# Edge counts of a graph kernel: ranges of five targets with one tile each, one-hots of two ranges by one comparison

### What does this kernel compute?

```python
e = ei_all[idx_i] + ej_all[idx_j]
e = jnp.where(e > 0, e, LEAKY_SLOPE * e)
alpha = _segment_softmax(e.astype(jnp.float32), idx_j, n)
msgs = alpha[:, None] * x[idx_j]
out = jax.ops.segment_sum(msgs, idx_i, num_segments=n)
return jax.nn.relu(out)
```

### What was edited?

A range has five targets in place of eight, and one tile of edges in place of two; ranges are laid out for each half block of 64 targets, 13 for a half, so a block has 26 ranges. The keys and low parts are kept as bf16. Two ranges form a pair, with one comparison of two tensors for both key one-hots (2x245) and one for both low-part one-hots (2x128): the row of numbers is repeated for the ranges, and each key is repeated along its row. The two products of a pair go side by side into one PSUM bank, and one copy takes both. A half block has six pairs and one single range; groups take three and four of these in turn. The lists are five gathers of 128 edges for each partition in place of three of 256, both for targets and for sources, after five in place of three that find the starts; the first node of a range and of the next one now come from a row of thresholds through TensorE.

```diff
-WN = 8
-WPB = P // WN
+WN = 5
+HALFB = P // 2
+WPH = -(-HALFB // WN)
+WPB = 2 * WPH
+UPB = 2 * (-(-WPH // 2))
...
-        KEYT = LIST[:, 0:2 * LW]
-        LOWT = LIST[:, 2 * LW:4 * LW]
-        at = 4 * LW
-        HOTK = LIST[:, at:at + 2 * SPAN].bitcast(BF).rearrange("p (q t c) -> p q t c", q=2, t=2)
-        at += 2 * SPAN
+        KEYT = LIST[:, 0:LW // 2].bitcast(BF)
+        LOWT = LIST[:, LW // 2:LW].bitcast(BF)
+        at = LW
+        HOTK = LIST[:, at:at + 2 * (SPAN + 1)].bitcast(BF).rearrange("p (q t c) -> p q t c", q=2, t=2)[:, :, :, 0:SPAN]
+        at += 2 * (SPAN + 1)
         HOTL = LIST[:, at:at + 2 * P].bitcast(BF).rearrange("p (q t c) -> p q t c", q=2, t=2)
         at += 2 * P
-        SPANS = LIST[:, at:at + SPAN // 2].bitcast(BF)
-        at += SPAN // 2
+        SPANS = LIST[:, at:at + (SPAN + 1) // 2].bitcast(BF)[:, 0:SPAN]
+        at += (SPAN + 1) // 2
         LOWS = LIST[:, at:at + P // 2].bitcast(BF)
...
+            UNITS = (((0, 1), (2,)), ((3, 4), (5, 6)))
+
+            def pair_number(d, b, j):
+                return d * UPB + b // 2 * (UPB // 2) + j
+
+            def parity(b, j):
+                return (b // 2 * (UPB // 2) + j) % 2
+
+            def members(j):
+                return range(min(2, WPH - 2 * j))
...
-                ck.step(v.tensor_copy(KEY, DSTI[:, :, 0:2 * P]))
-                ck.step(v.tensor_tensor(KEY, KEY, per(NODEW[:], 2 * P), ALU.subtract))
-                v.tensor_scalar(MORE, KEY, float(WN), 4096.0, ALU.is_ge, ALU.mult)
+                ck.step(v.tensor_copy(KEY, DSTI[:, :, 0:P]))
+                ck.step(v.tensor_tensor(MORE, KEY, per(NEXTW[:], P), ALU.is_ge))
+                v.tensor_scalar(MORE, MORE, 4096.0, None, ALU.mult)
+                ck.step(v.tensor_tensor(KEY, KEY, per(NODEW[:], P), ALU.subtract))
                 ck.step(v.scalar_tensor_tensor(KEY, HIF, float(WN), KEY, ALU.mult, ALU.add))
                 ck.step(v.scalar_tensor_tensor(KEY, KEY, -float(SPAN // 2), MORE, ALU.add, ALU.add))
                 dve.sem_inc(keys_ready, 1)
...
             def make_hot(dve, d, b, js):
-                keys = dve.snap(d * (2 * WPB) + b * 8, min_val=0, max_val=2 * DWIN - 8)
+                keys = dve.snap(d * WPB + b // 2 * WPH, min_val=0, max_val=DWIN - WPH)
                 for j in js:
-                    q = j % 2
-                    dve.wait_ge(counted, window_number(d, b, j) + 1)
-                    for tile in range(2):
-                        c = 2 * j + tile
-                        v.tensor_scalar(HOTK[:, q, tile, :], SPANS, KEYT[:, ds(keys, 8)][:, c:c + 1], None, ALU.is_equal)
-                        ins = v.tensor_scalar(HOTL[:, q, tile, :], LOWS, LOWT[:, ds(keys, 8)][:, c:c + 1], None, ALU.is_equal)
-                    ins.then_inc(hot_made, 1)
+                    q, n, c = parity(b, j), len(members(j)), 2 * j
+                    dve.wait_ge(counted, pair_number(d, b, j) + 1)
+                    v.tensor_tensor(HOTK[:, q, 0:n, :], times(SPANS, n),
+                                    per(KEYT[:, ds(keys, WPH)][:, c:c + n], SPAN), ALU.is_equal)
+                    v.tensor_tensor(HOTL[:, q, 0:n, :], times(LOWS, n),
+                                    per(LOWT[:, ds(keys, WPH)][:, c:c + n], P), ALU.is_equal).then_inc(hot_made, 1)
 
             def count(pe, d, b, js):
                 for j in js:
-                    q = j % 2
-                    pe.wait_ge(hot_made, window_number(d, b, j) + 1)
-                    pe.wait_ge(kept_counts, window_number(d, b, j) + 1)
-                    for tile in range(2):
-                        last = t.matmul(PS[3 + 4 * q][:, 0:SPAN], HOTL[:, q, tile, :], HOTK[:, q, tile, :],
-                                        start=tile == 0, stop=tile == 1)
+                    q = parity(b, j)
+                    pe.wait_ge(hot_made, pair_number(d, b, j) + 1)
+                    pe.wait_ge(kept_counts, pair_number(d, b, j) + 1)
+                    for w in members(j):
+                        last = t.matmul(PS[3 + 4 * q][:, w * SPAN:(w + 1) * SPAN], HOTL[:, q, w, :], HOTK[:, q, w, :],
+                                        start=True, stop=True)
                     last.then_inc(counted, 1)
 
             def keep_counts(act, d, s, b, js):
                 for j in js:
-                    q = j % 2
-                    act.wait_ge(counted, window_number(d, b, j) + 3)
+                    q = parity(b, j)
+                    act.wait_ge(counted, pair_number(d, b, j) + 3)
                     if b == 0 and j == 0:
                         act.wait_ge(counts_out, d * 16 + 16)
-                    at = (b * 4 + j) * WN
-                    a.copy(STAGE[:, s, :, at:at + WN],
-                           PS[3 + 4 * q][:, 0:SPAN].rearrange("p (h n) -> p h n", n=WN)).then_inc(kept_counts, 1)
+                    at = b // 2 * HALFB + 2 * j * WN
+                    nodes = min(2 * WN, HALFB - 2 * j * WN)
+                    if len(members(j)) == 2:
+                        a.copy(STAGE[:, s, :, at:at + nodes].rearrange("p h (w n) -> p w h n", w=2),
+                               PS[3 + 4 * q][:, 0:2 * SPAN].rearrange("p (w h n) -> p w h n", w=2, n=WN)).then_inc(kept_counts, 1)
+                    else:
+                        a.copy(STAGE[:, s, :, at:at + nodes],
+                               PS[3 + 4 * q][:, 0:SPAN].rearrange("p (h n) -> p h n", n=WN)[:, :, 0:nodes]).then_inc(kept_counts, 1)
...
-                sp.wait_ge(kept_counts, d * WPB + (WPB + 2))
+                sp.wait_ge(kept_counts, d * UPB + (UPB + 2))
...
-                        make_hot(dve, d, b, (0, 1))
+                        make_hot(dve, d, b, UNITS[b % 2][0])
...
-                        make_hot(dve, d, b, (2, 3))
+                        make_hot(dve, d, b, UNITS[b % 2][1])
```

More of the change, by code:

```diff
@@ L197, in build @@
         NODEW = sb("NODEW", [P, LB3])
+        NEXTW = sb("NEXTW", [P, LB3])
         STARTF = sb("STARTF", [P, LB3])
@@ L461, in table0 @@
             list_in, list_chain = sem("t0_lin"), sem("t0_lchain")
-            THR = BIG[:, 0:LW]
-            CMP = BIG[:, LW:LW + TG * LW // 2].bitcast(BF).rearrange("p (g w) -> p g w", g=TG)
-            at = LW + TG * LW // 2
+            LH = -(-(LW + 1) // WPH)
+            THR = BIG[:, 0:LH * WPH]
+            at = LH * WPH
+            CMP = BIG[:, at:at + TG * LW // 2].bitcast(BF).rearrange("p (g w) -> p g w", g=TG)
+            at += TG * LW // 2
             ONEB = BIG[:, at:at + 1].bitcast(BF)[:, 0:1]
@@ L503, in _ @@
                                 for grp in range(TG):
-                                    last = t.matmul(PS[5][:, i:i + 1], CMP[:, grp, i * P:(i + 1) * P], ONEB,
-                                                    start=grp == 0, stop=grp == TG - 1)
+                                    t.matmul(PS[5][:, i:i + 1], CMP[:, grp, i * P:(i + 1) * P], ONEB,
+                                             start=grp == 0, stop=grp == TG - 1)
+                            for i in range(LB3):
+                                for k in range(2):
+                                    last = t.matmul(PS[5][:, 8 + 8 * k + i:9 + 8 * k + i], THR[0:1, i * P + k:(i + 1) * P + k],
+                                                    ONE[0:1, 0:1], start=True, stop=True)
                             last.then_inc(list_count, 1)
@@ L509, in _ @@
                 def _(pool):
[L510 to L512 removed]
+                    g.iota(THR, [[HALFB, LH], [WN, WPH]], base=0, channel_multiplier=0, allow_small_or_imprecise_dtypes=True)
                     g.iota(SPANS, [[1, SPAN]], base=-(SPAN // 2), channel_multiplier=0,
@@ L540, in _ @@
                     for grp in range(TG):
-                        ins = v.tensor_scalar(CMP[:, grp, :], THR, FIRSTS[:, grp:grp + 1], None, ALU.is_gt)
+                        ins = v.tensor_scalar(CMP[:, grp, :], THR[:, 0:LW], FIRSTS[:, grp:grp + 1], None, ALU.is_gt)
                     ins.then_inc(list_cmp, 1)
@@ L545, in _ @@
                             dve.wait_ge(list_count, 1)
+                            v.tensor_copy(NODEW[:], PS[5][:, 8:8 + LB3])
+                            v.tensor_copy(NEXTW[:], PS[5][:, 16:16 + LB3])
                             cl.step(v.tensor_scalar(ROWF, PS[5][:, 0:LB3], -1.0, 0.0, ALU.add, ALU.max))
@@ L1066, in edges0 @@
             S = Node(sem, "e0")
[L1067 to L1072, removed]
+            KEY, LOWF, HIF, MORE = (lists(i) for i in range(1, 5))
+            HII, LOWI = (lists(i).bitcast(I32) for i in range(5, 7))
+            UNITS = (((0, 1), (2,)), ((3, 4), (5, 6)))
[5 more added lines that the diff above has]
+                return range(min(2, WPH - 2 * j))
             def unpack(dve):
@@ L1085, in unpack @@
                 dve.sem_inc(keys_ready, 1)
-                over, early = SC[:, 0:LB3], SC[:, 4:4 + LB3]
+                over, early = SC[:, 0:LB3], SC[:, 8:8 + LB3]
                 v.tensor_scalar(early, NODEW[:], float(DB * P), float(G0 * U * P), ALU.is_equal, ALU.mult)
```

(26 more changed lines are left out.)

4 lines of the change are left out of this document (2 added, 2 removed).

### What did one profiled run look like?

The page is one execution under the profiler, slowest core; times in us unless marked ns, Lnnn a source line. Parts: engine busy times, 40 slices in busy tenths (PEclk is TensorE's granted clock), DMA queues, the critical chain, the costliest instruction groups (busy, mean ns, idle before and its releaser), DMA issues. The chain is left out here.

```text
span 4388.0 us, 68490 instructions
## 1 busy us (share of the span) xinstructions
PE 2605.5 (59%) x18061; PEld 2226.3 (51%) x18061; DVE 2360.9 (54%) x6832; ACT 982.4 (22%) x2806; POOL 2939.1 (67%) x3036
## 2 busy tenths in 40 slices
PE   2466676667646667662899997767743333333331
PEld 2444454445435555552899997666633333333330
DVE  5577888778863323333666666877732222222224
ACT  0133334333320001110344441111111111111112
POOL 2777667667647755552577777777737777777775
PEclk7566666666657777775555556777865565556555
DMA  4333343433434534433566667887745455445443
GB/s 116 82 104 106 104 120 107 118 101 107 118 81 106 120 100 107 103 82 57 161 181 182 181 181 215 251 251 252 254 132 132 131 131 131 131 131 131 131 131 90
DMA packets 453282, 598.33 MB, mean 136 GB/s; under 512 B 112874, under 2 KB 320830, under 8 KB 450078
## 3 DMA queue, kind: packets, MB, share of 16 engines
q1 hardware_dynamic: 342386, 385.66, 28.7%
q0 software_dynamic: 96672, 200.47, 20.2%
q10 hardware_dynamic: 14000, 9.82, 0.7%
HBM read 419.22 MB, written 180.95 MB: 137 GB/s over the span
## 5 line engine op out<-in xcount | busy, mean ns | idle before, releaser
L613 POOL DMA_INDIRECT G<-table,IC x2128 | 2032.9, 955 | 970.6 <-issue 636.7
L3298 DVE TENSOR_TENSOR_SCAN GW<-BIG,GW,PS 128x512 f32<-128x512 bf16 x208 | 266.2, 1280 | 779.3 <-PE PS L3273 747.8
L3273 PE MATMUL PS<-IDENT,G 128*128 128x128 f32 x832 | 204.4, 427 | 679.0 <-DMA G<-table,IC 679.0
L2892 POOL DMA_INDIRECT G<-table,IC x448 | 467.2, 1043 | 192.8 <-issue 139.2
L3273 PEld LDWEIGHTS PS<-IDENT,G 128*128 128x128 f32 x832 | 162.9, 223 | 716.0 <-DMA G<-table,IC 521.8
L2892 POOL DMA_INDIRECT G<-table2c,IC x384 | 369.9, 963 | 125.0 <-issue 116.2
L1253 PE MATMUL PS<-SEL,GW 128*128 128x96 f32 x1664 | 365.9, 410 | 71.8 <-DVEq L1327 71.8
L1253 PEld LDWEIGHTS PS<-SEL,GW 128*128 128x128 f32 x1664 | 341.8, 313 | 124.1 <-DVEq L1327 124.1
L2906 PE MATMUL PS<-BIG 128*128 128x49 f32 x1680 | 377.5, 412 | 1.1 <-ACT BIG L2841 1.1
L2906 PEld LDWEIGHTS PS<-BIG 128*128 128x128 f32 x1680 | 371.3, 333 | 1.3 <-ACT BIG L2841 1.3
L1849 PE MATMUL PS<-SEL,G 128*128 128x96 f32 x928 | 193.3, 394 | 236.4 <-issue 180.5
(11 more groups left out here) (375 smaller groups left out, 4686.7 us busy)
## 6 DMA issues: line engine op xcount, KB each, us to landing
rows_ahead<-G SPq DMA_DIRECT2D x104, 520.0 KB, 4.2
running_max<-BIG SPq DMA_DIRECT2D x105, 512.0 KB
G<-table,IC POOLq DMA_INDIRECT x2576
GW<-source_in_block SPq DMA_DIRECT2D x160, 256.0 KB
SCRATCH<-rows_ahead SPq DMA_DIRECT2D x78, 520.0 KB
SCRATCH<-edge_places SPq DMA_DIRECT2D x209, 192.0 KB
edge_counts<-BIG SPq DMA_DIRECT2D x22, 1568.0 KB, 6.0
BIG<-run_mask SPq DMA_DIRECT2D x104, 256.0 KB
```

The source lines that it names most:

```text
L613: pool.indirect_dma_start(out=G[:, b, u, 0:width], out_offset=None, in_=table, in_offset=bass.IndirectOffsetOnAxis(ap=IC[:, b * U + u:b * ...
L2892: pool.indirect_dma_start(out=GS[:, b, u, 0:width], out_offset=None, in_=table, in_offset=bass.IndirectOffsetOnAxis(ap=IC[:, b * U + u:b * ...
L3273: last = t.transpose(PS[2 * q + u // 4][:, (u % 4) * P:(u % 4 + 1) * P], G[:, b, u, 0:D], IDENT[:])
L3298: v.tensor_tensor_scan(RM[:, q, h * 512:(h + 1) * 512], MB[:, q, h * 512:(h + 1) * 512], PS[2 * q + h][:], before, ALU.min, ALU.max).then_ ...
```

### How fast was the old version?

| | before |
|---|---|
| time, median of 3 runs | 4388.26 us (4387.03 to 4395.6) |
| profiled execution, its own time and its span | 4389.75 us, 4388.0 us |
| busy over the span: PE, DVE, ACT, POOL | 2605.5, 2360.9, 982.4, 2939.1 us |
| of 300 us in the counting turns (600 to 900): PE, DVE, ACT, POOL | 201.61, 238.00, 116.02, 202.84 us |
| granted TensorE clock there, share of full speed | 0.64 |
| one-hot of the key, 128x392 bf16 (L1120, x704), mean | 354 ns |
| one-hot of the low part, 128x128 bf16 (L1121, x704), mean | 250 ns |
| count matmul, 392 columns (L1130, x704), mean | 445 ns |
| copy of the counts, 128x392 (L1141, x352), mean | 485 ns |
| gather of one tile of rows (L613, x2128), mean and idle before all of them | 955 ns, 970.6 us |

### Did it help?

The edit saved 1.1% of the run time.

| | before | after |
|---|---|---|
| time, median of 4 runs each | 4387.65 us (4385.91 to 4395.6) | 4340.62 us (4332.34 to 4341.94) |
| span of the profiled execution | 4388.0 us | 4340.1 us |
| busy over the span: PE, DVE, ACT, POOL | 2605.5, 2360.9, 982.4, 2939.1 us | 2537.4, 2313.8, 1007.5, 2968.4 us |
| first weighting of rows in the edge loop | 126.45 us | 141.85 us |
| last weighting of rows in the edge loop | 1255.67 us | 1206.49 us |

The ratio is 0.9885 with a 95% interval of 0.9868 to 0.9903: 47 us faster, where 24 us were forecast (the ratio goes by the means of the four runs, 4389.2 and 4338.9 us, which lie 50 us apart). The last four rows are starts, and distances between starts, of the same instruction (L1322 before, L1339 after), read from the timelines.

The account below looks back on a forecast made before the run. VectorE was taken to set the pace of the 22 counting turns; one-hots of 12.5 us plus 1.5 us stalls become about 12.9 us, saving 1.1 us a turn, 24 us, against 1 us for list gathers: 4364 us, range 4338 to 4386 us.

Parts of the forecast that it names:

- lighter one-hots on VectorE: In the 22 counting turns VectorE sets the pace; cheaper one-hots there save 1.1 us a turn, 24 us in all.
- the sum: One-hots of a counting turn with stalls fall to about 12.9 us, saving 1.1 us a turn, 24 us; predicted 4364 us.
- the stalls of the one-hots: VectorE's one-hots before the change are held up about 1.5 us a turn; after, 12.1 us becomes about 12.9 us with stalls.
- the time ahead of the loop: Six more list gathers before the edge loop fall mostly into GpSimd's idle time and cost 1 us.
- The cost of the comparison of two tensors: On VectorE, one column a cycle as in f32: 0.58 us for 490 columns, 0.34 for 256, 0.92 us a pair.
- the repeated key: One key element read again and again was taken to keep VectorE's bf16 comparison at the f32 rate, one column a cycle.
- The ceiling: GpSimd's gathers limit a group to 10.0 us, so lighter VectorE returns at most about 1.2 us a group, near 105 us.
- The forecast's way to the slower side: Long comparisons collide with GpSimd's gathers, each stalling 0.15 us more, losing the gain and 10 us: 4400 us; slower had 0.13.

### Why the forecast had the right direction and half the size

The forecast was 24 us, the result 47 us by the medians (49 us in the profiled executions). The main cause of the gain is the one that was named, lighter one-hots on VectorE, which set the pace before: a turn of the edge loop (four groups of gathers) inside a lap fell from 41.9 to 39.9 us, and without the idle time at the loop's jumps the 22 counting turns gained 48 us. The step that failed is the sum: the stalls of the one-hots were mis-sized, the idle time at the jumps was missing, and the time ahead of the loop was put near zero.

- **The cost of the comparison of two tensors was right.** Forecast were 0.58 and 0.34 us from start to start for 490 and 256 columns, the rate of the f32 instruction with 768 columns in 0.87 us; measured were 0.58 and 0.33 us. That the repeated key is the reason was only assumed then. With the second operand read at a step of one (a kernel that leaves out the true keys) the same 490 columns took 0.32 us. The Trainium skill ("Vector Engine (DVE) Microarchitecture Reference", section 5.1) has both: two results a cycle for 2-byte operands with a step of one, one result where an element is read again and again. The runs agree.
- **The stalls of the one-hots were mis-sized.** The forecast took the time for which the one-hots are held up from 1.5 us a turn to 0.8 us, which made the saving 1.1 us a turn. They went to nearly nothing: the mean of the long comparison, 670 ns, is its median, and the one-hots of a turn take 12.1 us in place of 14.0 us, a saving of 1.9 us a turn or 42 us. This term is short by 18 us. The turns gained 0.3 us more than that, 6 us in all, in VectorE's other instructions; this was not taken apart.
- **The jump back of the loop was not looked at.** VectorE's counting loop has two turns a lap, and at each of ten jumps it idles with no releaser: 68 us in all before, 52 us after, so 16 us more. The rows that the forecast rested on showed only stretches between two jumps. In the kernel before, this idle time lies on the path: with laps of eleven turns, and nothing else changed, the kernel before went from 4401.61 to 4343.60 us.
- **The time ahead of the loop was put at 1 us and is 15 us.** The forecast placed six more list gathers into GpSimd's idle time. That time was not free. VectorE waited 5.96 us for the first kind of them, and its table work ended 8.3 us later. And the reduction over partitions starts 6 to 8 us after the last list gather; before the change this just coincided with the end of VectorE's table work. Moving the ten new small matmuls out of the way left the start of the loop at 141.7 us, against 141.9 us, though that stretch began 2 us late in that execution, so as far as this shows they hold back about 2 us. That the later and longer row of list gathers holds the rest is read from the timeline and was not tried by a run.
- **The sum in the trace**: 42 us by the one-hots, 6 us in the rest of the turns and 16 us at the jumps are won, 15 us are lost ahead of the loop. That is the 49 us left at the end of the loop.
- **The ceiling was too high.** The forecast let a lighter VectorE give back time down to 10.0 us a group, the pace of the gathers without counting. The two-tensor comparisons lengthen the gathers, 995 ns in place of 963 ns each: those that overlap one take 1026 ns, the others 962 ns, and with a comparison to a scalar on ranges of five both take about 952 ns. So a group needs 10.4 us and a turn 41.6 us. The changed kernel is close to this limit but does not wait at it: GpSimd waited 0.6 us in 800 us for a slot, against 75 us before, while VectorE, with its jumps, takes 42.2 us a turn and never waits for rows. The forecast's way to the slower side, a collision of the long comparisons with the gathers, was there, but it fell on GpSimd and not on VectorE. Taking all 52 us of jump stalls out of the changed kernel (laps of one turn) gave only 9 to 13 us, since the gathers then set the pace.

That the forecast lay only 23 us off is in part luck: the missing 16 us at the jumps and the 14 us too few ahead of the loop nearly cancel.

What the change is worth therefore depends on the loop around it. With laps of eleven turns in both, it brings 14 us (4343.60 to 4329.76 us), not 47 us. The longer laps gave the kernel before 58 us, and the changed kernel only 11 to 17 us, because there the gathers bind. And its two parts pull apart. Ranges of five alone, with the comparison to a scalar kept, took 4314.32 us where the kernel before took 4393.79 us. The comparison of two tensors alone, on ranges of eight, took 4475.79 us. Two ranges cost 0.70 us by scalars and 0.91 us by two tensors, and the scalars leave the gathers at 952 ns.

Open are the length of a jump stall, which was 2, 4.4, 5 or 9 us in different kernels and did not follow the position of the loop in two tries, and why it sometimes comes as two stalls of 4 us.

### What carries over to other kernels?

Before making an instruction on the bounding engine cheaper, work out what the next engine needs for the same turn, with the stretching that the new form brings to it; here 41.6 us of gathers lay just under the 42.2 us of the changed kernel's turn and took most of what longer laps would have brought, and a comparison with a scalar, in more instructions, beat one of two tensors on both engines. Look at the end of a lap as well as at its middle: the idle time with no releaser at each jump back was worth 58 us in the kernel before. A longer lap took it away, and a shorter lap, whose code was still too long, made the kernel slower. Idle time of an engine ahead of a reduction that must start up behind its last instruction is not free room.

### What did the runs show of the hardware?

- VectorE's stall at a jump back: none in a lap of 260 instruction records, mostly 3 to 9 us at each jump in laps of 308, 333, 468, 516, 612 and 662 records, about 2 us in one of 534. With the lap of 260 the instruction queue fetched once in 800 us, 58 times in the changed kernel with 516. The Trainium skill ("Runtime: NRT & Kernel Launch", section "Instruction fetch mechanics") says that a taken branch to a target outside a window of two 16 KiB pages, 256 instructions each, has to fetch before it goes on. The counts of fetches agree with this as a cause, which no run proves; laps of 308 and 333, which are shorter than such a window, stalled nevertheless.
- The mean of an indirect gather depended on VectorE's work beside it. With ranges of five it was 952 ns with bf16 comparisons to a scalar, 972 ns with about 7 us a turn of two-tensor comparisons, 995 ns with 12.1 us of them; with ranges of eight it was 963 ns with scalars and 987 ns with about 20 us of two-tensor comparisons. In the changed kernel the gathers that overlapped one took 1026 ns, the others 962 ns. The Trainium skill ("GPSIMD Engine Reference", section 1) states that GpSimd's SBUF interface is shared with VectorE and contended by instructions with two SBUF inputs or in a two-port mode; the runs agree on the first, and no run here was made to separate the second.
- A reduction over partitions on GpSimd started 6.0 to 7.8 us after the end of the last list gather in all fourteen traces. In those with ranges of five, VectorE's input for it had been ready for about 8 us.
